# A routed feed-forward layer with paged lists of tokens: each block scatters its gated results, and a plain pass sums them

## The diff under test

The rows that experts own are handed out in pages of 512 as they come: where an expert's count passes a page's end, it gets the next free page, so that blocks are simply pages 0 to 142. A row of xs grows from 256 to 288 floats: behind the token come its 16 probabilities and 16 places. All of xs is filled with zeros and blank places during the attention part. Each routed block picks gate and place of its rows (PAY), the copy out of PSUM multiplies by the gate, and GpSimd scatters the block's 512 rows to their places in yt by 4 indirect DMAs. ScalarE copies the block's weights, and VectorE makes the low half. The shared groups stand among the routed blocks (six ahead of them), and store their sum with the residual. At the end a pass reads each group's 2 MB of yt and 0.5 MB of yd, adds with three VectorE instructions, and stores the result.

```diff
-CAP = B * S
-ROWS = NRT * CAP
 RT = 512
-NT = B * S * TOPK // RT + NRT
+
+NT = (B * S * TOPK + NRT * (RT - 1)) // RT
+
+SETS = -(-NT // 4)
+SET = 4 * RT
 NU = NT + G
+
+W = E + 2 * NRT
+
+AHEAD = 6
...
+def ffn_units():
+
+    out = [("S", g) for g in range(AHEAD)]
+    rest = G - AHEAD
+    g = AHEAD
+    for t in range(NT):
+        out.append(("R", t))
+        while g < G and (g - AHEAD + 1) * NT <= (t + 1) * (rest + 1):
+            out.append(("S", g))
+            g += 1
+    return out
...
 def ffn_steps():
 
-    out, up = [("WC", 0), ("WC", 1), ("TR", 0), ("TR", 1)], 0
-    for t in range(NU + 1):
-        if t < NU:
-            for _ in range(1 if t < NT else NSH):
+    out, up = [], 0
+    for u in range(-2, NU + 1):
+        if 0 <= u < NU:
+            while up < len(UPS) and UPS[up][0] == u:
                 out.append(("U", up))
                 up += 1
-        if t + 2 < NT:
-            out.append(("WC", t + 2))
-        if t + 2 < NU:
-            out.append(("TR", t + 2))
-        if t > 0:
-            out.append(("DN", t - 1))
-            if t % 4 == 0 and t // 4 <= G:
-                out.append(("IX", t // 4 - 1))
-        if t > NT:
-            out.append(("SUM", t - 1 - NT))
+        if u + 2 < NU:
+            kind, n = UNITS[u + 2]
+            out.append(("TR", u + 2))
+            if kind == "R":
+                out.append(("PAY", n))
+        if 0 < u:
+            out.append(("DN", u - 1))
+        if u + 2 < NU and UNITS[u + 2][0] == "R":
+            out.append(("WC", UNITS[u + 2][1]))
     return out
...
-        xs = nc.dram_tensor("xs", (ROWS, E), F32).ap()
-        ys = nc.dram_tensor("ys", (NT * RT, E), F32).ap()
+        xs = nc.dram_tensor("xs", (SETS * SET, W), F32).ap()
+
+        yt = nc.dram_tensor("yt", (B * S * TOPK + SET, E), F32).ap()
         x2d = nc.dram_tensor("x2d", (B * S, E), F32).ap()
         yd = nc.dram_tensor("yd", (B * S, E), F32).ap()
...
+            def make_empty(k):
+
+                rows = xs[k * SET:(k + 1) * SET, :].rearrange("(p r) w -> p r w", p=P)
+                sp.dma_start(rows[:, :, 0:E], empty[:, :].unsqueeze(1).broadcast_to([P, 4 * GT, E])).then_inc(emptied[k % 4], 16)
...
+            def load_unit(u):
+                kind, n = UNITS[u]
+                if kind == "R":
+                    if n == 0:
+                        for k in range(4):
+                            sp.wait_ge(sent[k], 16 * TOPK * B // 4)
+                    sp.dma_start(xr[u % 3][:, :, :], block_rows(xs, n * RT)).then_inc(xr_in[u % 3], 16)
                 else:
-                    g = t - NT
-                    sp.dma_start(xr[t % 3][:, :, :], token_rows(x2d, g)).then_inc(xr_in[t % 3], 16)
-                    if g < 2:
-                        load_y(g)
-
+                    sp.dma_start(xr[u % 3][:, :, 0:E], token_rows(x2d, n)).then_inc(xr_in[u % 3], 16)
+                    if n < 2:
+                        load_y(n)
...
+            def load_gathered(g):
+                sp.dma_start(gb[g % 4][:, :, :, :].rearrange("p i k e -> p (i k e)"),
+                             yt[g * P * GT * TOPK:(g + 1) * P * GT * TOPK, :].rearrange("(p r) e -> p (r e)", p=P))\
+                    .then_inc(gb_in[g % 4], 16)
+
+            def load_rest(g):
+                sp.dma_start(rr[g % 4][:, :, :], token_rows(yd, g)).then_inc(rr_in[g % 4], 16)
+
+            for g in range(4):
+                load_gathered(g)
+                load_rest(g)
+            for g in range(G):
+                sp.wait_ge(added, g + 1)
+                sp.dma_start(token_rows(out, g), rr[g % 4][:, :, :]).then_inc(stored[g % 4], 16)
+                if g + 4 < G:
+                    load_gathered(g + 4)
+                if 0 < g < G - 3:
+                    sp.wait_ge(stored[(g - 1) % 4], 16 * ((g - 1) // 4 + 1))
+                    load_rest(g + 3)
...
+            def WC(t):
+                if t == 0:
+                    act_e.wait_ge(table_in, 16)
+                if t >= 3:
+                    wait_filled(act_e, FFN_BANKS["DN"](BLOCK[t - 3])[1], "DN", BLOCK[t - 3])
+                k = 2 * (t % P) + t // P
+                e = act_e.value_load(flat[0:1, k:k + 1], min_val=0, max_val=NRT - 1)
+                ac(wt[t % 3][:, :, :, :].rearrange("p a b e -> p (a b e)"),
+                   wall[:, bass.ds(e, 1), :, :, :].rearrange("p n a b e -> p (n a b e)"), ACT.Copy).then_inc(wc, 1)
...
+                    wait_filled(act_e, b, "DN", u)
+                    act_e.wait_ge(paid, 2 * (n + 1))
+                    wait(act_e, put[n % 4], 16 * GT * (n // 4))
+                    for q in range(2):
+                        ins = ac(yo[n % 4][:, q, :], banks[b][:, q * E:(q + 1) * E], ACT.Copy, scale=gt[:, n % 8, q:q + 1])
+                    ins.then_inc(drain[b], 1)
...
+                each = [P, GT, NRT]
+                link(v.tensor_tensor(key[:, :, :], rk[:, 0:GT, :], base[:, :].unsqueeze(1).broadcast_to(each), ALU.add))
                 v.tensor_tensor(base[:, :], rk[:, GT, :], base[:, :], ALU.add).then_inc(drain[1], 1)
-                link(v.tensor_tensor(key[:, :, :], key[:, :, :], gm[g % 2][:, 0:GT, :], ALU.mult))
+                wait_drained(dve, 1, "RK", g)
+
+                v.tensor_tensor(over[:, :, :], key[:, :, :], bound[:, :].unsqueeze(1).broadcast_to(each), ALU.is_ge)
+                link(v.tensor_tensor(cross[:, :], base[:, :], bound[:, :], ALU.is_gt))
+                link(v.tensor_tensor_scan(taken[:, 1:1 + NRT], one16[:, :], cross[:, :], taken[:, 0:1], ALU.mult, ALU.add))
+                v.tensor_tensor(pages[:, g, :], taken[:, 1:1 + NRT], cross[:, :], ALU.mult)
+                link(v.scalar_tensor_tensor(move[:, :], taken[:, 0:NRT], float(RT), bound[:, :], ALU.mult, ALU.subtract))
+                v.tensor_copy(taken[:, 0:1], taken[:, NRT:1 + NRT])
+                v.scalar_tensor_tensor(bound[:, :], cross[:, :], float(RT), bound[:, :], ALU.mult, ALU.add)
+                v.tensor_tensor(key[:, :, :], key[:, :, :], shift[:, :].unsqueeze(1).broadcast_to(each), ALU.add)
+                link(v.tensor_tensor(move[:, :], move[:, :], shift[:, :], ALU.subtract))
+                v.tensor_tensor(cross[:, :], cross[:, :], move[:, :], ALU.mult)
+                link(v.tensor_tensor(over[:, :, :], over[:, :, :], move[:, :].unsqueeze(1).broadcast_to(each), ALU.mult))
+                v.tensor_tensor(shift[:, :], shift[:, :], cross[:, :], ALU.add)
+                link(v.tensor_tensor(key[:, :, :], key[:, :, :], over[:, :, :], ALU.add))
+                link(v.scalar_tensor_tensor(key[:, :, :], key[:, :, :], 1.0, gm[g % 2][:, 0:GT, :], ALU.add, ALU.mult))
+
+                v.tensor_tensor_scan(place[:, :], ones[:, :], gm[g % 2][:, 0:GT, :].rearrange("p i r -> p (i r)"),
+                                     place0[:, g:g + 1], ALU.mult, ALU.add)
                 for i in range(GT):
                     ins = v.max(pk[:, i, :], key[:, i, :])
                 link(ins)
-                v.tensor_scalar(idx[:, g * GT:(g + 1) * GT, :], pk[:, :, 0:TOPK], -1.0, None, ALU.add).then_inc(rows_set, 1)
-                v.tensor_copy(keys_of[:, g * GT:(g + 1) * GT, :], pk[:, :, 0:TOPK])
-                for i in range(GT):
-                    ins = v.tensor_tensor(eq[:, i, :, :], key[:, i:i + 1, :].broadcast_to([P, TOPK, NRT]),
-                                          pk[:, i, 0:TOPK].unsqueeze(2).broadcast_to([P, TOPK, NRT]), ALU.is_equal)
-                link(ins)
-                for i in range(GT):
-                    ins = v.tensor_tensor(eq[:, i, :, :], eq[:, i, :, :],
-                                          prob[g % 2][:, i:i + 1, 0:NRT].broadcast_to([P, TOPK, NRT]), ALU.mult)
-                link(ins)
-                link(v.reduce_sum(gw[:, g * GT:(g + 1) * GT, :], eq[:, :, :, :], AX.X))
-                wait_drained(dve, 1, "RK", g)
+                v.tensor_copy(payload(g)[:, :, :, 1], place[:, :].rearrange("p (i r) -> p i r", i=GT)).then_inc(rows_set, 1)
+                link(v.tensor_scalar(idx[:, g * GT:(g + 1) * GT, :], pk[:, :, 0:TOPK], -1.0, None, ALU.add))
...
+            for g in range(G):
+                p = g % 4
+                dve.wait_ge(gb_in[p], 16 * (g // 4 + 1))
+                dve.wait_ge(rr_in[p], 16 * (g // 4 + 1))
+                pair = [gb[p][:, :, k:k + 2, :].rearrange("p i k e -> p i (k e)") for k in (0, 2)]
+                v.tensor_tensor(pair[0], pair[0], pair[1], ALU.add).then_inc(add_done, 1)
+                dve.wait_ge(add_done, 2 * g + 1)
+                v.tensor_tensor(rr[p][:, :, :], rr[p][:, :, :], gb[p][:, :, 0, :], ALU.add).then_inc(add_done, 1)
+                dve.wait_ge(add_done, 2 * g + 2)
+                v.tensor_tensor(rr[p][:, :, :], rr[p][:, :, :], gb[p][:, :, 1, :], ALU.add).then_inc(added, 1)
...
+            def PAY(t):
+
+                u = BLOCK[t]
+                pool.wait_ge(xr_in[u % 3], 16 * (u // 3 + 1))
+                if t == 0:
+                    pool.wait_ge(table_in, 16)
```

(169 more changed lines are left out.)

253 lines of the change are left out of this document (91 added, 162 removed).

## What the kernel has to compute

```python
x = x + xattn(layernorm(x), ctx, ctx, Wq, Wk, Wv, Wo)          # 16 heads of 16
xt = layernorm(x)
up_s = einsum('th,seh->tse', xt, shared_up)
shared = einsum('tse,she->th', gelu(up_s), shared_down)
probs = softmax(xt @ router_w.T)
topk_p, topk_i = top_k(probs, 4)
gate = zeros_like(probs).at[arange(T)[:, None], topk_i].add(topk_p)
act = gelu(einsum('th,reh->tre', xt, routed_up)) * gate[:, :, None]
routed = einsum('tre,rhe->th', act, routed_down)
out = x + shared + routed
```

## Baseline

| | before |
|---|---|
| timed, median | 3178.5 us |
| profiled execution, time / span | 3191.69 / 3190.0 us |
| mean granted TensorE clock | 0.834 |
| PE (TensorE) busy | 2318.8 us (73%) |
| VectorE (DVE) busy | 1572.5 us (49%) |
| GpSimd (POOL) busy | 1752.2 us (55%) |
| ScalarE (ACT) busy | 966.4 us (30%) |
| DMA moved | 420.44 MB, mean 132 GB/s |

### Its profile

One profiled execution on the slowest core, in us unless ns is written; L12 is line 12 of the kernel. 1 busy time (PEld: TensorE's weight loads), 2 busy tenths in 40 slices (PEclk: granted clock), 3 DMA queues, 4 the chain that ended last, 5 costly groups with the idle time before them and its releaser, 6 DMA issues.

```text
span 3190.0 us, 55120 instructions
## 1 busy us (share of the span) xinstructions
PE 2318.8 (73%) x20672; PEld 1676.8 (53%) x20672; DVE 1572.5 (49%) x4485; ACT 966.4 (30%) x1826; POOL 1752.2 (55%) x1716
## 2 busy tenths in 40 slices
PE   6888888888888888888886299999995444433452
PEld 3655555555555555555554188888883223222231
DVE  3545455454545454545453278888862323332233
ACT  2333333333323333333332055555551100100010
POOL 3355545455555555555553556666666566557565
PEclk8988888888989889989887599999997666655665
DMA  4223222222222222222221277777785454445443
GB/s 172 67 70 98 71 95 67 80 87 84 84 74 87 74 87 74 87 74 87 74 79 49 73 258 276 276 275 277 276 293 160 138 163 150 141 132 159 148 147 110
DMA packets 207222, 420.44 MB, mean 132 GB/s; under 512 B 25585, under 2 KB 124913, under 8 KB 206962
## 3 DMA queue, kind: packets, MB, share of 16 engines
q1 hardware_dynamic: 157810, 282.65, 26.3%
q0 software_dynamic: 49152, 134.28, 12.8%
HBM read 215.50 MB, written 201.33 MB: 131 GB/s over the span
## 4 chain that ended last, share of the span: by engine, by line
PE 41%; DVE 19%; another core or an unknown queue 17%; issue 9%; ACT 6%; POOL 6%; DMA 1%; DVEq 0%; POOLq 0%; SPq 0%
POOL gb L1019 6%; PE A L432 6%; PE A L471 5%; PE A L381 4%; DVE ms L692 4%; PE A L354 4%; PE A L556 4%; PE A L534 4%; PE A L412 3%; PE A L449 3%; DVE A L912 3%; PE A L516 3%; DVE xl L877 2%; ACT pr L600 2%
## 5 line engine op out<-in xcount | busy, mean ns | idle before, releaser
L1019 POOL DMA_INDIRECT gb<-ys,idx x512 | 491.0, 959 | 296.1 <-issue 176.0
L979 POOL DMA_INDIRECT xs<-xn,idx x512 | 504.0, 984 | 223.1 <-issue 154.6
L692 DVE TENSOR_REDUCE ms<-A 128x4 f32<-128x512 f32 x512 | 317.6, 681 | 338.7 <-remote 281.2
L600 ACT ACTIVATE pr<-A 128x512 f32<-128x512 f32 x512 | 265.6, 602 | 554.9 <-PE A L436 307.7
L631 ACT ACTIVATE act<-A 128x512 f32<-128x512 f32 x208 | 123.6, 598 | 736.9 <-remote 337.8
L556 PE MATMUL A<-wsh,act 128*128 128x256 f32 x512 | 170.9, 467 | 223.4 <-issue 175.4
L516 PE MATMUL A<-ident,xr 128*128 128x128 f32 x1408 | 193.0, 282 | 152.7 <-issue 60.2
L516 PEld LDWEIGHTS A<-ident,xr 128*128 128x128 f32 x1408 | 168.6, 145 | 203.0 <-issue 136.1
L1001 POOL TENSOR_TENSOR hl<-act,hh 128x512 fp32r<-128x512 f32 x144 | 187.5, 1302 | 147.0 <-DVE hh L883 147.0
L556 PEld LDWEIGHTS A<-wsh,act 128*128 128x128 f32 x512 | 118.0, 236 | 265.0 <-issue 250.0
L556 PE MATMUL A<-wt,hh 128*128 128x256 f32 x1152 | 241.9, 293 | 0.0
(11 more groups left out here) (155 smaller groups left out, 4703.7 us busy)
## 6 DMA issues: line engine op xcount, KB each, us to landing
xr<-xs SPq DMA_DIRECT2D x144, 512.0 KB
ys<-yo SPq DMA_DIRECT2D x144, 512.0 KB, 3.9
xb<-in_x SPq DMA_DIRECT2D x32, 512.0 KB
cg<-in_ctx_t SPq DMA_DIRECT2D x32, 512.0 KB, 3.7
yd<-xb SPq DMA_DIRECT2D x32, 512.0 KB, 3.0
x2d<-xn SPq DMA_DIRECT2D x32, 512.0 KB
xr<-x2d SPq DMA_DIRECT2D x32, 512.0 KB
yr<-yd SPq DMA_DIRECT2D x32, 512.0 KB
```

The lines of the kernel that those rows point to most:

```text
L600: ac(pr[:, 4 * b:4 * b + 4, :].rearrange("p h s -> p (h s)"), banks[4 + b][:, :], ACT.Exp, scale=SCALE)\
L692: v.reduce_max(ms[n % 2][:, b, 0:4], banks[b][:, :].rearrange("p (h t) -> p h t", h=4), AX.X)\
L979: q.indirect_dma_start(xs, bass.IndirectOffsetOnAxis(ap=idx[:, n, k:k + 1], axis=0), x2[g % 4][:, i, :], None).then_inc(sent[g % 4], 16)
L1019: q.indirect_dma_start(gb[p][:, i, k, :], None, ys, bass.IndirectOffsetOnAxis(ap=idx[:, n, k:k + 1], axis=0)).then_inc(got[p], 16)
```

## Measured

Change in run time: +0.94%.

Over ten timed executions each the changed kernel took 3202.96 us (3191.22 to 3234.61) and the kernel before 3178.93 us (3168.41 to 3183.12): ratio 1.0094, 95% interval 1.0064 to 1.0125, so 0.9% slower, outside the predicted range and on the other side.

The account below looks back on a forecast made before the run. Before, TensorE was taken to hold attention and the routed stage; after, GpSimd to pace the blocks, TensorE close behind. 1840 + 20 + 930 + 325 = 3115 us of span, so 3105 us timed, range 3000 to 3200 us.

Parts of the forecast that it names:

- What bounds the kernel before: Whole kernel before: TensorE holds attention and 550 us of routed blocks; 800 us of shared groups have TensorE at clock 0.65.
- The price of a scatter: Routed blocks: each scatter costs GpSimd 1.27 us like a gather, so four cost 5.1 us a block.
- The rest of GpSimd's block: Routed blocks: reading the expert and two small copies add 1.3 us on GpSimd, making 6.4 us a block.
- So GpSimd sets the pace, TensorE close behind: Blocks with shared groups among them: GpSimd needs 6.4 us, TensorE 5.4; 143 blocks at 6.5 us are 930 us.
- The rival that the prediction named: Block stage: scatters, lower clock and chain waits add up, 7.5 us a block, 3255 us total; slower had chance 0.18.
- Attention and the way to the first block: Stages before the routed blocks: 1840 us, plus 20 us allowed for emptying xs and seven more small instructions a group.
- The DMA engines have room: Attention: emptying xs adds 85 MB, for which the DMA engines, at a share of 0.24, have room.
- The summing pass: End of the kernel: 101 MB moved in 281 us (full share) to 365 us (routed stage's rate), taken as 325.

Follow-up runs that it names:

- the disturbed execution of 7081.84 us: The changed kernel with no edit, in the profiled execution that came with the result: 7081.84 us; a second profiled execution of the same kernel took 3209.02 us.

## Review

### Why the prediction was wrong

The main cause of the measured outcome: the four scatters that GpSimd issues for each routed block. With them the stage of blocks and shared groups took 1024 us, 7.20 us a block; with one plain store in their place it took 730 us, 5.13 us a block, TensorE busy for 728 of them at full clock, and the kernel 2917 us instead of 3203; with two scatters a block beside that store 733 us and 2895 us. It is not GpSimd's own time that fills the stage: a block costs GpSimd 5.27 us, and it stood still for 283 us of the stage until VectorE had copied a result out. What the trace shows in its place is that TensorE's signals "result ready" come late while GpSimd issues one scatter after another: of 252 signals that fell 6 us or more after the start of such a row one came on time (median delay 4.9 us), and ScalarE and VectorE waited 591 us in sum for late ones; with the plain store all 860 came on time. The second cause is attention, 45 us longer with 85 MB of fill and a longer ranking beside it, where 8 MB were zeroed before; the two were not separated. Both together ate what was won by taking away the gathering stage.

Point by point, from the prediction's sum (start of the block stage 1860, stage 930, pass 325 us, in all 3115 us of span) to the measured span of 3207 us, taking the first load of a block (1878 us) and the first load of the pass (2953 us) as the cuts; the three terms were off by +18, +145 and -71 us, together the 92 us:

- What bounds the kernel before was read rightly in the main: 548 us of blocks with TensorE full, then 793 us in which 512 gathers at 1.27 us went through GpSimd and TensorE ran at clock 0.65. What it did not see is that the late signals were there already: ScalarE and VectorE waited 814 us in sum for TensorE's signals in the gathering stage, and not once in the routed stage, in which GpSimd issued no gather or scatter.
- The price of a scatter (1.27 us) was right: 1.26 to 1.29 us from one to the next. The rest of GpSimd's block was over-estimated: 5.27 us in all against 6.4.
- The step that failed is "So GpSimd sets the pace, TensorE close behind", the term of 143 blocks at 6.5 us, 930 us: it priced the stage at the slower engine's own work and put the waits between the engines at nothing. The stage took 1075 us, with GpSimd busy or issuing for some 764 of them: what the trace shows beside its scatters is not GpSimd without a break but signals of TensorE that come late, and GpSimd, ScalarE and VectorE waiting for them in turn. With all shared groups ahead of the blocks, a block took 6.36 us though GpSimd and TensorE need 5.27 and 3.8; with shared groups among them, 7.20. That the term is only 145 us short is partly luck: with the measured 5.27 us a block it would have been 754 us.
- The rival that the prediction named (scatters, a lower clock and the waits of the chain add up, 7.5 us a block) has the right number for this stage, 1075/143 = 7.5 us, and waits do add up in it. It did not name what makes them long, the late signals, and its total of 3255 us was 52 us above the measured time, since it priced the summing pass at 325 us as well.
- Attention and the way to the first block were priced at 20 us more and cost 45 (first block's load at 1878 against 1833 us). "The DMA engines have room" was read from a share of 0.24 and did not hold: with a second 75 MB of zeros attention grew by 95 us, at a share of 0.51.
- The summing pass was over-priced: 254 us against 325. The page of the kernel before shows no stage above 293 GB/s, but the pass ran at 411 GB/s. The Trainium skill (DMA: Bandwidth & Descriptors, Where 436 GB/s comes from) gives 435 GB/s as the ceiling of the SBUF side and about 358 GB/s, one core's share of HBM, as what binds transfers between HBM and SBUF. The trace does not agree with the second: loads and stores together moved 411 GB/s here, on the only core in use. The mean lies below the first.

Of the smaller suspects, ScalarE's weight copy costs nothing that can be told (without it 3195 us, inside the changed kernel's spread), and the gelu that stays in its PSUM bank until VectorE has made both halves costs 26 us (with the gelu into SBUF 3177 us, as fast as before).

What stays open is why signals of TensorE come late in a row of scatters; the traces show when, and not what holds them, and no run held them up by anything but scatters and gathers. Nor did any run change the length of the rows alone, such as four scatters a block with pauses between them, so GpSimd's work for a block and the length of the rows are not separated. That late signals make the rows longer (blocks finish late and close together, and their scatters then follow one another, eight or twelve in a row) is argued from the timeline and not shown by a run. The granted clock of 0.92 in the stage, against 1.00 with the plain store, is the smaller part: TensorE was busy for 811 us instead of 728, 83 of the 294 us.

### What to carry to other kernels

When indirect DMAs move to a stage that TensorE fills, the larger of the two engines' times for a block is not its price: at 3.0 us of GpSimd's work against 5.1 of TensorE's the scatters were free, at 5.3 against 5.1 they cost 286 us, 2 us a block. Look in the profile for waits named "remote" (their release can be put to no record) in which ScalarE or VectorE wait for a TensorE bank, and at what GpSimd does meanwhile; here they stood beside rows of eight or more scatters or gathers, in the kernel before as well. A low DMA share is no proof that 85 MB beside a tuned stage are free.

### What the runs showed of the hardware that was not expected

The late signals of TensorE: they are in the kernel before too, in the stage in which GpSimd issues gathers, from 2397 to 3190 us. The longest waits there (us, times, longest):

```profile
DVE A L903 <- remote: 346.5, 20, 41.8
ACT act L631 <- remote: 337.8, 21, 54.8
```

The summing pass, large contiguous loads and 1 KB rows on one queue, from 2955 to 3195 us in the changed kernel:

```profile
DMA packets 36588, 98.60 MB, mean 411 GB/s; under 512 B 1473, under 2 KB 32509, under 8 KB 32509
```

In the disturbed execution of 7081.84 us everything but TensorE kept its durations (a scatter 966 ns, the pass 255 us from its first load), while matmuls of 256 columns started 0.42 us apart, 3.5 times the 0.12 us of the other executions, at a recorded clock of 1.00:

```profile
5008.75 0.73 PE L620 MATMUL A<-wt,hl 128*128 128x256 f32 x1
5009.17 1.16 PE L620 MATMUL A<-wt,hh 128*128 128x256 f32 x2
5010.01 0.74 PE L620 MATMUL A<-wt,hl 128*128 128x256 f32 x1
```

So the recorded clock is not all that sets TensorE's speed; what held it back there, none of these runs shows. It was seen in one execution only. The Trainium skill (TensorE: Matmul & The Clock Gate, Seeing it yourself) warns that clock events in trn2 profiles were seen to be unreliable; a recorded 1.00 beside matmuls 3.5 times as far apart agrees with that.
